# A new order of steps on four engines, three one-column activations on ScalarE, and more filler matmuls in the tail of a two-layer Perceiver

### What is the reference?

```python
x = x + L0_xattn(layernorm(x), ctx)       # local cross attention: query i sees 16 of 512 keys, 16 heads
x = x + L0_attn(layernorm(x))             # RWKV: token shift, running max, exponentials, scans over 32 steps
x = x + L0_ffn(layernorm(x))              # 8 experts, top 2 by sqrt(softplus(logit)), silu, and a shared expert
x = x + L1_xattn(layernorm(x), ctx, mask) # full cross attention over 512 masked keys, softmax, 16 heads
x = x + L1_attn(layernorm(x))             # linear attention, then a feed-forward part with two exact gelus
x = x + L1_ffn(layernorm(x))              # 16 experts, top 1, capacity 32: softmax gate, dispatch, relu, combine
```

### Which lines change?

Three activations of one column are added on ScalarE, whose result nobody reads: an Exp ahead of the wait for the norm that follows the first Silu pair (half 0), a Gelu ahead of the first wait of the feed-forward part (half 0), and an Exp ahead of the wait for the gate's argument. The strings of TURNS are written anew for all four engines: the same steps in another order, and 39 filler steps (G) in the tail instead of 25. No other instruction changes.

```diff
 TURNS = {
     "PE": (
...
-        "T b2 T2 S T2 V b T2 b V T2 S T2 V T2 S T a V T2 S T2 c T2 c T2 S T V2 T c S T2 c T V T2 c T S V c T2 "
-        "c T2 S T c T2 L c V T2 c S b c T2 V T V T c T2 c V c d3 c d G2 d4 G2 d G d c d c G8 d c d6 G5 d3 V "
-        "G2 d G5 d6 T d11 c d S d2 "),
...
+        "V T b T b T2 V S T3 V T2 S T V c T2 S T2 c T V T2 S T2 V T S c T P T c T2 V T c S T a T V c T2 c S "
+        "T2 c T2 c V T2 c S c b T2 V T V S T c T2 c V d c d2 G T G3 c d2 G d L2 d G3 a G d2 c G d c d G9 V G2 "
+        "b G d c d G d4 G3 d G3 d c G d G d G d G V G3 c G3 d6 S d5 T d10 "),
     "DVE": (
...
     "ACT": (
-        "L2 P2 L P3 L a L5 P L3 P2 a2 P a P a4 P5 L P3 L2 a L2 a2 L a2 L P a L2 a2 L a P b P b3 P a b3 P2 S3 "
...
-        "T S2 T S T S2 T2 S3 T S2 c T S T S2 T2 S T c4 S3 T S T S2 P T S2 T2 a S3 T2 S4 T c T c5 d c d c d3 c "
-        "d10 T d "),
+        "L2 P2 L P4 a L8 P2 L a2 P a2 P a P a2 P3 L P4 L2 a L2 a2 L a L a2 L2 a2 P L2 a P b P b2 a P b2 P b2 "
...
+        "T2 S2 T S T S2 T S T S T S3 T S T S c T S2 T S2 T S c b c3 S T S T2 S3 T2 S4 T S T2 S3 T c T S c4 P "
+        "c d c S d c b d5 c T2 d6 c d4 "),
     "POOL": (
-        "L a L a5 b L a2 b a3 b a b7 a b2 c3 d c d c d4 b c ")}
+        "L a L a4 b a L a2 b a3 b a b10 c2 L b c d c d a c d a c d2 c d2 ")}
...
+        probe = sb("probe", 1)
...
+            def table(func):
+
+                s.activation(probe[:, :], half[:, 0:1], func)
+
...
+                if h == 0:
+                    act.wait_ge(sig("half_ready"), 2)
+                    table(ACT.Exp)
                 normT(h, lnT[:, cols(h)], A[:, HTOK:])
...
                 normT(h, lnT[:, cols(h)], A[:, HTOK:], scale=wt("gamma"), bias=wt("beta"))
                 yield
+                if not h:
+                    table(ACT.Gelu)
                 for n in range(4):
                     act.wait_ge(sig("ffh_ps"), 2 * h + n // 2 + 1)
...
             def experts():
                 yield from linear_stages(1)
+                table(ACT.Exp)
                 act.wait_ge(sig("gate_arg"), 2)
```

### What does the profiler show before the change?

The page is one execution under the profiler, slowest core; times in us unless marked ns, Lnnn a source line. Parts: engine busy times, 40 slices in busy tenths (PEclk is TensorE's granted clock), DMA queues, the critical chain, the costliest instruction groups (busy, mean ns, idle before and its releaser), DMA issues.

```text
span 233.9 us, 5254 instructions
## 1 busy us (share of the span) xinstructions
PE 221.1 (95%) x1982; PEld 156.6 (67%) x1982; DVE 176.4 (75%) x507; ACT 131.6 (56%) x289; POOL 34.7 (15%) x55
## 2 busy tenths in 40 slices
PE   7999999999999999699999999999999988899995
PEld 6432785666885887456567766677678676688495
DVE  2476726999874699997995979988989767736572
ACT  2204462445487364989996988978969620213030
POOL 2020001050213137202220230020001031210000
PEclk9999999999999999999997999999999999997999
DMA  6999979400000000016000610000009999100001
GB/s 187 410 431 454 411 272 224 94 0 0 0 4 0 3 0 1 0 24 158 3 3 1 153 32 0 3 3 1 3 3 359 430 420 401 57 0 0 3 3 45
DMA packets 2906, 26.88 MB, mean 115 GB/s; under 512 B 449, under 2 KB 705, under 8 KB 1345
## 3 DMA queue, kind: packets, MB, share of 16 engines
q1 hardware_dynamic: 2880, 26.54, 31.2%
HBM read 26.28 MB, written 0.26 MB: 113 GB/s over the span
## 4 chain that ended last, share of the span: by engine, by line
PE 62%; DVE 13%; issue 12%; ACT 7%; DMA 3%; POOL 2%; POOLq 0%; SPq 0%; DVEq 0%; ACTq 0%
PE bank L1407 10%; PE bank L1283 6%; PE bank L1222 6%; PE bank L1393 6%; PE bank L1261 4%; PE bank L1423 4%; DVE ctx_sb L942 3%; DMA ctx_sb<-ctx 3%; PE bank L1206 2%; ACT ctx_sb L570 2%; PE bank L1628 2%; PE bank L1292 2%; PE bank L1618 2%; PE bank L1602 2%; PE bank L1366 1%
## 5 line engine op out<-in xcount | busy, mean ns | idle before, releaser
L570 ACT ACTIVATE ctx_sb<-ctx_sb,small_sb 128x512 f32<-128x512 f32 x64 | 45.8, 720 | 2.5 <-DVE small_sb L942 2.4
L942 DVE CUSTOM_DVE_ANT_0 ctx_sb<-bank,mask_sb 128x512 f32<-128x512 f32 x64 | 41.7, 681 | 3.7 <-PE bank L1407 2.2
L1407 PE MATMUL bank<-early_sb,ctx_sb 128*128 128x128 f32 x256 | 36.9, 281 | 1.9 <-DVE work_sb L953 1.0
L1407 PEld LDWEIGHTS bank<-early_sb,ctx_sb 128*128 128x128 f32 x256 | 28.3, 142 | 15.5 <-ACT ctx_sb L570 8.9
L379 POOL TENSOR_TENSOR rstd_sb<-veps_sb,minus_half_sb 128x2 f32<-128x2 f32 (+1 forms) x15 | 11.3, 754 | 135.9 <-DVE veps_sb L662 121.5
L581 ACT COPY work_sb<-bank 128x512 f32<-128x512 f32 x40 | 22.8, 577 | 7.4 <-PE bank L1407 5.4
L1393 PE MATMUL bank<-k_sb,work_sb 32*128 32x512 f32 x128 | 18.5, 639 | 1.7 <-DVE small_sb L942 1.2
L1226 PEld LDWEIGHTS bank<-late_sb,ctx_sb 128*128 128x128 f32 x128 | 15.8, 192 | 3.4 <-issue 3.1
L710 DVE SCALAR_TENSOR_TENSOR work_sb<-bank,early_sb,work_sb 128x512 f32<-128x512 f32 x16 | 11.7, 748 | 7.8 <-PE bank L1261 7.2
L1423 PE MATMUL bank<-work_sb,v_sb 128*32 128x128 f32 x512 | 17.1, 275 | 0.1
L953 DVE COPY work_sb<-bank 128x512 f32<-128x512 f32 x24 | 16.4, 682 | 0.2 <-PE bank L1407 0.2
(11 more groups left out here) (265 smaller groups left out, 400.4 us busy)
## 6 DMA issues: line engine op xcount, KB each, us to landing
k_sb<-moe_w SPq DMA_DIRECT2D x1, 4096.0 KB, 13.5
ctx_sb<-moe_w SPq DMA_DIRECT2D x1, 4096.0 KB, 17.1
ctx_sb<-ctx SPq DMA_DIRECT2D x3, 1024.0 KB, 15.2
late_sb<-late SPq DMA_DIRECT2D x1, 2966.5 KB, 21.6
mask_sb<-ctx_tok SPq DMA_DIRECT2D x1, 2048.0 KB, 13.8
v_sb<-ctx_tok SPq DMA_DIRECT2D x1, 2048.0 KB, 27.7
mask_sb<-mask SPq DMA_DIRECT2D x4, 512.0 KB, 7.7
mask_sb<-mask SPq DMA_DIRECT2D x8, 256.0 KB, 4.5
```

Source lines behind the costliest of these rows:

```text
L570: s.activation(sc[u % NSC], sc[u % NSC], ACT.Exp, bias=smin[:, u:u + 1], scale=-1.0, accum_out=rsum[:, u:u + 1]).then_inc(sig("p1_ready"), 1)
L942: v.tensor_tensor_reduce(sc[u % NSC], bank[SB[u % GROUPS]][:, :], mask[:, KEYS * b:KEYS * (b + 1)], MASK_BIG, 3e38, ALU.add, ALU.min, smin ...
L1407: last = nc.tensor.transpose(bank[TB[u % 2]][:, P * k:P * (k + 1)], sc[u % NSC][:, P * k:P * (k + 1)], wt("ident"))
```

### How fast was the old version?

| what | value |
|---|---|
| time, median of 3 | 237.03 us (235.11 to 238.44) |
| the profiled execution | 235.64 us, span 233.9 us |
| TensorE busy | 221.1 us, 95% of the span |
| VectorE, ScalarE, GpSimd busy | 176.4, 131.6, 34.7 us |
| granted TensorE clock, mean | 0.985; slices of 0.7 at 123 to 129 us and 211 to 216 us |
| TensorE's busy tenths, 187 to 205 us | 8, 8, 8 of ten; 9 or more from 99 to 187 us |
| chain that ended last | TensorE 62%, VectorE 13%, issue 12%, ScalarE 7% |
| idle of ScalarE before the two pairs of biases ahead of the first Gelu | 0.73 us before 182.22, 1.30 us before 184.36 |
| load of the last Exp table | at 210.93, 1.28 us; its exponential at 212.84, after 0.63 us idle for VectorE |

### What was expected?

The prediction took TensorE, busy 221.1 of 233.9 us, to bound nearly the whole span. From 237.03 us it took 0.3 (Gelu load) and 1.2 (clock) and added 0.5 (fillers): 236.0 us, range 232.0 to 239.0.

### What happened to the run time?

The edit saved 0.68% of the run time.

| | before | changed |
|---|---|---|
| median | 236.01 us (17 runs, 234.27 to 239.32) | 234.74 us (17 runs, 232.99 to 237.26) |
| ratio | | 0.9932, 95% interval 0.9905 to 0.9960 |
| profiled execution | 235.64 us, span 233.9 us | 234.76 us, span 233.0 us |
| granted clock in it, mean | 0.985 | 0.993 |

What follows compares the result with a forecast made beforehand.

Steps and rivals of the forecast that it cites:

- The fillers hold the clock in the tail: Tail's second dispatch: 39 filler steps for 25 hold the clock; 1.27 us return if so, 1.2 us counted.
- The new order as such gives nothing: TensorE's full stretch, about 100 to 183 us: a new order moves work without removing any; nothing gained.
- The early Gelu load is worth 0.3 us: First Gelu: load moved ahead of ScalarE's biases; about 0.7 us vanishes there, 0.3 us reaches the end.
- The two Exp loads are worth nothing: Exp loads ahead of a norm and the gate's exponential: already done before needed, 0 us each.
- Fillers in the way cost 0.5 us: Tail: filler steps of about 0.26 us, a few too long ahead of ready work; 0.5 us lost.

### Why the prediction came out right in time, and where its steps failed

**The main cause.** TensorE has fewer stretches at half clock (1.2 GHz for 2.4). Each lowers the mean granted clock of a run by about 0.0075. Counted by that, the kernel before had 2.4 of them on average (28 runs, mean clock 0.983) and the changed kernel 0.5 (15 runs, 0.996). One costs 1.15 us by the kernel before (mean span 232.66 us at a mean clock of 0.993, 234.95 at 0.978) and 1.42 by the changed one (231.76 at 1.00, 233.18 at 0.993). So 1.8 fewer are worth 2.1 to 2.6 us. At equal clock the changed kernel is no faster: 233.18 for 232.66 us at 0.993, 0.5 us slower (where the one low stretch of these runs of before lay isn't on record). Together that is a gain of 1.6 to 2.1 us; the measured ratio, 0.9932, is 1.6 us. It is the new order of steps that brings the clock: with only the 25 fillers of before the changed kernel had a mean clock of 0.998, without the three activations (and with all fillers) 0.999, while TensorE's old order in the tail brought it down to 0.990.

**How near the sum came, and by what luck.** The forecast took 1.0 us off (0.3 + 1.2 - 0.5), from a median of three runs of 237.03 us; 17 runs of the kernel before gave 236.01. Its gain from the clock, 1.2 us, is about half of the 2.1 to 2.6 above, as it counted on the second dispatch alone. Its loss of 0.5 us is as large as that at equal clock, but by luck: it was put down to fillers, which cost the changed kernel nothing (below). And in a range of 7 us a time that lies inside says little of the steps.

**The fillers hold the clock in the tail: half right.** The forecast let 14 more filler steps bring 1.2 us back in the second dispatch. The size was right for that place: its eight matmuls took 1.96 us for 3.16. The cause was wrong. The changed kernel with only the 25 fillers of before kept the clock (mean 0.998) and took 0.9916 of the time of before. The 39 fillers put into the old order gave a ratio of 1.0035 and a mean clock of 0.983, beside 0.987 without them. In the one trace kept of that kernel the second dispatch was at full clock too (1.96 us) while other stretches had lost it, so whether fillers help that place in the old order stays open.

**The new order as such gives nothing: the step that failed.** The forecast put the new order at nothing, since it removes no work from a TensorE that is always busy. With TensorE's old order in the tail and the new orders elsewhere, the mean clock was 0.990, between 0.983 and 0.996; with the new tail in the old kernel it was 0.990 as well. So the new order of TensorE's tail takes away about one low stretch; the rest, about another, is left for the new orders ahead of the tail. The saturated stretch didn't get shorter by the new order as work, that part stood: from the first matmul of the scores to the first norm of the tail it took 96.5 us in both profiled runs, each with one low stretch in it. With 25 fillers and no low stretch it took 94.9 us, so there one low stretch cost 1.6. The rows of its two ends, before, changed, and changed with 25 fillers:

```profile
90.12 1.14 PE L1393 MATMUL bank<-k_sb,work_sb 32*128 32x512 f32 x8 [0.25 <-POOL work_sb L405]
...
186.66 0.49 DVE L644 BATCH_NORM_STATS2 stats_sb<-x_tok_sb 128x6 f32<-128x128 f32 x2
```

```profile
90.54 1.14 PE L1405 MATMUL bank<-k_sb,work_sb 32*128 32x512 f32 x8 [0.17 <-POOL work_sb L407]
...
187.04 0.49 DVE L656 BATCH_NORM_STATS2 stats_sb<-x_tok_sb 128x6 f32<-128x128 f32 x2
```

```profile
91.52 1.14 PE L1405 MATMUL bank<-k_sb,work_sb 32*128 32x512 f32 x8 [0.17 <-POOL work_sb L407]
...
186.42 0.49 DVE L656 BATCH_NORM_STATS2 stats_sb<-x_tok_sb 128x6 f32<-128x128 f32 x2
```

The rest of the difference in the two profiled runs lies at the ends: the changed kernel came to the first matmul of the scores 0.42 us later, and took 1.26 us less from the first norm of the tail to the end, of which the second dispatch alone makes 1.20.

What the forecast left out is that such a stretch too can run at half clock in some runs and not in others. The windows view of 118 to 130 us shows it (length, then busy time of TensorE, its weight loads, VectorE, ScalarE and GpSimd, the granted clock, DMA): first the changed kernel, then the changed kernel with 25 fillers. TensorE is as busy in both; the clock fell in the first alone.

```profile
118.00:130.00 12.00, 11.89 (x122) 9.24 (x111) 8.16 (x25) 9.87 (x20) 1.16 (x1) 0.86 0.01 2
```

```profile
118.00:130.00 12.00, 11.89 (x134) 8.82 (x132) 9.60 (x31) 11.41 (x25) 2.14 (x1) 1.00 0.01 2
```

**The early Gelu load is worth 0.3 us: mis-sized, and its sign hangs on the order.** Put alone into the kernel before, the three activations cost 0.85 us at equal clock (ratio 1.0100, in which more low stretches have a part: mean clock 0.978 beside 0.987). The load of 1.28 us doesn't fit into ScalarE's idle 0.73 us ahead of the first biases and delays them; TensorE then stops for 0.62 us at the second pair of FFN matmuls, and the other half's first steps stand behind it. In the new order, where the first of those steps stands ahead of that pair, the activations are worth 1.05 us (at full clock 232.81 us without them, 231.76 with them). The forecast had seen that the other half's norm was the limit in the old order, and had not asked what the new order does to it: without the early load its transposes stand on TensorE for 1.0 us behind the matmuls that wait for the Gelu.

The Trainium skill, in "ScalarE: Activation LUTs", section "What ACT_TABLE_LOAD costs", gives a load of about 1283 ns for every set and a drain of about 1380 ns with it. The trace agrees on the load (1.28 us) and shows no drain of that size: in the kernel before, the biases ended at 185.20 us, the load began at 185.22 and the Gelu at 186.51, so the whole switch cost 1.31 us.

**The two Exp loads are worth nothing: right for one.** The load ahead of the gate, which the forecast took to be done before it was needed, still was: it and the activation behind it ended 0.42 us before the gate's exponential could begin. The other, ahead of a norm of half 0, which was to end before that norm's transposes began, ran from 85.96 to 87.24 us, and with the activation behind it kept ScalarE 0.4 us from transposes that were through at 86.97; in the new order it begins 1.7 us later than before, which the forecast had not followed.

**Fillers in the way cost 0.5 us: not found.** With 25 or 39 fillers the changed kernel takes the same 231.76 us at full clock. In the old order the levels disagree: 39 fillers took 232.6 us (one run) for 232.67 with 25 at a mean clock of 0.993, 234.30 for 233.55 at 0.985, and 235.03 for 235.18 at 0.978.

**What stays open.** Which steps of the order take the low stretches away isn't settled. The old TensorE order under the changed orders of the others took 6.0% longer than before, the changed orders of TensorE and VectorE under the old ones of ScalarE and GpSimd 2.35% longer: these mixtures bring waits of their own. The tail's part is tied to TensorE's order there by putting it in and taking it out (0.006 to 0.007 of mean clock each way, though the kernel with the old tail is also 0.67 us slower at full clock); the part ahead of the tail is only known to belong to the four orders together. Why one order loses the clock more often than another, no run here shows.

### What carries over to other kernels?

Group the runs by the mean granted clock before a change of a per cent is explained: here the whole gain lies between levels of the clock, and at equal level the change is a small loss (233.18 for 232.66 us). An activation that loads a table early was worth 1.05 us in one order of steps and cost 0.85 in another, where another chain's steps stood behind what it delayed; look at which steps follow on the waiting engine's queue. Orders of several engines that were made together shouldn't be judged one engine at a time: parts of this change cost 2 to 6%.

### What did the runs show of the hardware that had not been expected?

What TensorE does, even over many microseconds, doesn't alone decide the granted clock. From 30 to 127 us the changed kernel with 39 fillers and that with 25 have the same 732 matmuls on TensorE, and in the two kept traces each starts 0.98 us earlier in the first, to within 0.01 us. Then the clock halved in the first and not in the second, and eight matmuls took 2.07 us for 1.16. Behind the low stretch the first trace was 0.62 us later, so it cost 1.60 us. First the changed kernel, then with 25 fillers:

```profile
122.77 1.13 PE L1361 MATMUL bank<-mask_sb,late_sb 8*128 8x256 f32 x4
...
126.32 2.07 PE L1378 MATMUL bank<-late_sb,mask_sb 128*128 128x128 f32 x8
```

```profile
123.75 1.13 PE L1361 MATMUL bank<-mask_sb,late_sb 8*128 8x256 f32 x4
...
127.10 1.16 PE L1378 MATMUL bank<-late_sb,mask_sb 128*128 128x128 f32 x8
```

The tail shows it once more. For 12 us up to the last fillers ahead of the second dispatch, the changed kernel with 25 fillers and that with TensorE's old order in the tail gave TensorE the same instructions at the same distances; then the ten filler instructions took 1.36 us and the dispatch's eight matmuls 2.02 in one trace, 2.01 and 2.95 in the other. The same program, too, ran at mean clocks from 0.971 to 0.993, which is one to four low stretches in a run of the kernel before.

The Trainium skill, in "TensorE: Matmul & The Clock Gate", section "What's actually happening", says that the monitor behind the gate runs freely and isn't restarted by a kernel, so that the moment of a change of clock differs from run to run. The two traces above, with the clock falling in one and not in the other behind the same work, fit that.
